# Two drains on GpSimd inside the expert loop of a fused adaLN, recurrent and mixture-of-experts kernel

**Profile.** The page is one execution under the profiler, slowest core; times in us unless marked ns, Lnnn a source line. Parts: engine busy times, 40 slices in busy tenths (PEclk is TensorE's granted clock), DMA queues, the critical chain, the costliest instruction groups (busy, mean ns, idle before and its releaser), DMA issues.

```text
span 282.0 us, 4509 instructions
## 1 busy us (share of the span) xinstructions
PE 263.5 (93%) x1593; PEld 219.6 (78%) x1594; DVE 196.7 (70%) x459; ACT 174.0 (62%) x295; POOL 126.8 (45%) x104
## 2 busy tenths in 40 slices
PE   6978999899999999999999799999999999999970
PEld 2664645366688788877588699999999999999970
DVE  3489589929947777879945879776858576766520
ACT  4148679676189336980868667939486684939100
POOL 8022503000051302358274538686674838394751
PEclk9979999999999999999999999999999999999996
DMA  6990000000003858235176679859392948437232
GB/s 191 379 334 1 2 1 0 0 2 0 0 2 104 273 160 169 30 113 205 62 248 211 162 210 231 260 164 289 95 310 58 329 113 272 121 58 186 28 38 37
DMA packets 32838, 38.40 MB, mean 136 GB/s; under 512 B 7964, under 2 KB 28444, under 8 KB 32796
## 3 DMA queue, kind: packets, MB, share of 16 engines
q1 hardware_dynamic: 27184, 30.56, 35.0%
q0 software_dynamic: 4928, 7.44, 11.8%
q10 hardware_dynamic: 700, 0.07, 0.2%
HBM read 32.10 MB, written 8.90 MB: 145 GB/s over the span
## 4 chain that ended last, share of the span: by engine, by line
PE 61%; DVE 14%; ACT 7%; DMA 6%; issue 5%; POOL 4%; POOLq 1%; SPq 0%; DVEq 0%; ACTq 0%
PE bank L1008 18%; PE bank L1051 12%; PE bank L691 9%; PE bank L616 4%; PE bank L788 4%; POOL x_rows L2070 2%; PE bank L1045 2%; PE bank L1044 2%; DMA x_rows<-h_rows,slot_b 2%; PE bank L995 2%; DVE u L1577 2%; PE bank L627 2%; DVE xhat L1480 1%; PE bank L635 1%; ACT tmp L1233 1%
## 5 line engine op out<-in xcount | busy, mean ns | idle before, releaser
L2111 POOL DMA_INDIRECT out_x<-y_tok,meta x24 | 52.5, 2186 | 34.2 <-DVE y_tok L1938 22.9
L1051 PE MATMUL bank<-w_hi,own 128*128 128x256 f32 x256 | 48.8, 284 | 0.2 <-issue 0.2
L1377 ACT ACTIVATE own_raw<-bank,b1c 128x320 f32<-128x320 f32 x64 | 33.4, 532 | 15.7 <-PE bank L1008 12.4
L1920 DVE TENSOR_TENSOR own<-own_raw,own 128x256 fp32r<-128x256 f32 x64 | 27.1, 424 | 22.5 <-issue 11.5
L1051 PEld LDWEIGHTS bank<-w_hi,own 128*128 128x128 f32 x256 | 41.1, 191 | 0.7 <-issue 0.4
L1008 PE MATMUL bank<-xe_hi,w_hi 128*128 128x320 f32 x128 | 40.0, 313 | 1.5 <-ACT xe_hi L1368 1.0
L1008 PE MATMUL bank<-xe_hi,w_lo 128*128 128x320 f32 x128 | 39.5, 309 | 0.0
L1008 PE MATMUL bank<-xe_lo,w_hi 128*128 128x320 f32 x128 | 39.5, 309 | 0.0
L1051 PE MATMUL bank<-w_lo,own 128*128 128x256 f32 x128 | 36.2, 283 | 0.0
L2101 POOL DMA_INDIRECT gb_rows<-gb_table,meta x24 | 24.9, 1038 | 12.6 <-issue 6.7
L1383 ACT ACTIVATE own<-own_raw 128x320 fp32r<-128x320 f32 x64 | 29.7, 481 | 0.0
(11 more groups left out here) (248 smaller groups left out, 607.7 us busy)
## 6 DMA issues: line engine op xcount, KB each, us to landing
e_raw<-in_L_ffn_w SPq DMA_DIRECT2D x16, 1024.0 KB
x_rows<-in_L_attn_x SPq DMA_DIRECT2D x1, 2560.0 KB
xe_tok<-x_rows SPq DMA_DIRECT2D x7, 256.0 KB
raw_m<-in_L_attn_up_W SPq DMA_DIRECT2D x2, 768.0 KB, 9.7
x_tok<-in_L_attn_x SPq DMA_DIRECT2D x2, 512.0 KB, 5.3
out_x<-x_tok SPq DMA_DIRECT2D x1, 1024.0 KB, 5.4
xe_tok<-x_rows SPq DMA_DIRECT2D x7, 128.0 KB
wmod<-in_L_wmod SPq DMA_DIRECT2D x1, 768.0 KB, 11.7
```

Of the source, the lines that this page charges most:

```text
L1051: ins = nc.tensor.matmul(bank[b][0:n, 0:D], l, r, start=False, stop=(c == KE - 1 and t == 2))
L1377: nc.scalar.activation(own_raw[:, f % 4, :], bank[b][:, 0:CAP], ACT.Gelu, bias=b1c[:, g:g + 1]).then_inc(drained[b], 1)
L1920: nc.vector.tensor_tensor(own_lo[e % 2][:, f, :], own_raw[:, f % 4, 0:whole], own_hi[e % 2][:, f, 0:whole].bitcast(F32), ALU.subtract)
L2111: nc.gpsimd.indirect_dma_start(out_rows, bass.IndirectOffsetOnAxis(ap=ids[0:n, e, k, E:E + 1], axis=0), y_tok[e % 2][0:n, k, :], None, com ...
```

**Old kernel.**

| what | us |
|---|---|
| median of three runs | 284.87 |
| the profiled execution: time | 283.8 |
| the profiled execution: span | 282.0 |
| TensorE busy | 263.5 (93%) |
| VectorE busy | 196.7 (70%) |
| ScalarE busy | 174.0 (62%) |
| GpSimd busy | 126.8 (45%) |
| of it the adds to the output (L2111), 24 instructions | 52.5 |
| of it the gathers of gates (L2101), 24 instructions | 24.9 |

**Reference program.**

```python
h = _layernorm(x) * (1 + ca) + sa
x = x + ga * _L0_attn_ref(h, ...)           # RMS norm, conv, RG-LRU, gated MLP
h = _layernorm(x) * (1 + cb) + sb
x = x + gb * _L0_ffn_ref(h, ...)

def _moe_forward(hidden_states, gate_w, w1, b1, w2, b2):     # E = 8, TOP_K = 2, F = 1024
    tokens = hidden_states.reshape(-1, h)
    router_probs = softmax(tokens @ gate_w)
    top_w, top_idx = top_k(router_probs, TOP_K)
    cw[t, top_idx] = top_w / sum(top_w)
    for e in range(E):
        hmid = gelu(tokens @ w1[e] + b1[e], approximate=False)
        combined += cw[:, e:e + 1] * (hmid @ w2[e] + b2[e])
    return combined + hidden_states
```

**Patch.** GpSimd's program gets two drains. The first stands behind the gathers for experts 0 and 1, ahead of the wait for the output's base. The second stands in the loop over the experts, in the pass of expert 4, behind the gather for expert 6. Nothing else changes.

```diff
                 gather_gb(0)
                 gather_gb(1)
+
+                nc.gpsimd.drain()
                 pool.wait_ge(base_in, 16)
                 for e in range(E):
                     add_y(e)
                     if e + 2 < E:
                         gather_gb(e + 2)
+                    if e == E - 4:
+                        nc.gpsimd.drain()
```

**Effect.** Change in run time: -0.93%.

The kernel takes 281.32 us with the two drains (median of 20 runs, 278.36 to 286.63), against 284.65 us without them in the same comparison (20 runs, 282.02 to 286.31). The ratio is 0.9907, 95% interval 0.9878 to 0.9936: some 2.65 us off, between 1.8 and 3.5. Ratios, here and in the experiments, leave disturbed executions out, so they aren't quite those of the medians.

The account below looks back on a forecast made before the run. TensorE sets the pace through the experts, then the last experts' adds, and GpSimd's closing drain the very end; 284.87 - 2.8 us off that drain = 282.1 us, 8 times in 10 between 280.9 and 285.0.

Parts of the forecast that it names:

- The end of the program belongs to GpSimd's closing drain: Program close: GpSimd's drain ends 3.3 us behind the last landing, read as work for 64 indirect DMAs.
- Its price: Closing drain's work per indirect DMA since the start: some 50 ns from the landing or 90 ns from the last instruction.
- the larger price: Closing drain, some 90 ns per DMA from GpSimd's last instruction: done before the landing, so all 3.2 us go.
- the smaller price: Closing drain, some 50 ns per DMA from the landing: 0.6 us for 12 DMAs left, so 2.7 us go.
- The forecast gain of 2.8 us: Whole kernel: 2.8 us taken off the close, 284.87 to 282.1 us.
- The second new drain fits its gap of 4.21 us: Pass of expert 4: 30 DMAs, 1.6 to 2.7 us; waiting for its gather may delay expert 5's adds under 1 us.
- The first new drain takes 1.1 to 2.0 us: Ahead of the base: the drain covers 22 DMAs (16 scatters, 6 gathers) within 4.41 us of idle time.
- The way to the other side: Drains have fixed length: the close stays 7.78 us, a new one outlasts its gap, giving 286 us; slower by over 1%: 0.05.
- The strongest rival: GpSimd's drains, raised in the follow-ups: the first drain behind indirect DMAs pays 3.1 us once, whatever their number; no chance given.

**Why the prediction was right, and where its sizes missed.**

The main cause of the gain: GpSimd's drain at the close of the program waits for the landing of GpSimd's indirect DMAs, and its length grows with the number of them issued since the drain before it. Before the change it had 64 to settle, ended 5.85 us behind the last add and 3.3 us behind SyncE's arrival at the close, and the program waited for it alone. With 52 of them settled earlier it ends 2.73 us behind the last add, some 2.2 of which are the landing. The 3.12 us between the two are the gain in the traces; the timed runs show 2.65 (1.8 to 3.5). The table has all drains that were run, in order of the DMAs they covered; one kernel had the first drain moved to right behind the 16 scatters and a third one in the pass of expert 5, behind the gather for expert 7. The landing is that of the last indirect DMA ahead of the drain, at the close read from the end of SyncE's wait for the adds:

| indirect DMAs covered | where | us from the last instruction to the drain's end | of it us behind the landing |
|---|---|---|---|
| 6 | close, with a third drain added | 2.68 | 0.3 |
| 6 | pass of expert 5, the third drain | 2.67 | 0.3 |
| 12 | close, after the change | 2.73 | 0.5 |
| 12 | close, second drain alone | 2.71 | 0.5 |
| 16 | behind the scatters, first drain moved there | 5.42 | 1.0 |
| 22 | ahead of the base, after the change | 6.36 | 1.1 |
| 22 | ahead of the base, first drain alone | 6.04 | 1.2 |
| 30 | pass of expert 4, after the change | 3.10 | 1.3 |
| 36 | pass of expert 4, first drain moved behind the scatters | 3.19 | 1.5 |
| 42 | close, first drain alone | 3.99 | 1.7 |
| 46 | close, 18 gathers left out, no new drain | 4.29 | 2.2 |
| 52 | pass of expert 4, second drain alone | 4.85 | not recorded |
| 64 | close, before | 5.85 | 3.5 |
| 64 | close, 18 gathers cut to 16 rows, no new drain | 5.77 | 3.5 |

Behind the landing the drain ends some 40 to 60 ns later for each DMA, in every row from 6 to 64 that has the landing. At 6 and 12 the landing is most of the time: SyncE's wait for it passes 2.3 us behind the last add after the change (276.5 - 274.25), and 2.4 with the third drain. That the rows don't matter is shown by the last line: 1632 rows fewer in the same 64 DMAs changed it by 0.08 us. The Trainium skill, in "DMA: Bandwidth & Descriptors", section "Anatomy of one DMA — SWDGE (gpsimd) path", puts some 2 us of fixed time on each such DMA, most of it for the receipt that the data has landed. The 2.3 us from the last add's end to its landing are near that; the 5.2 us of the last gather ahead of the first new drain are not, and there the measurement decides.

Point by point, as the prediction had it:

- The end of the program belongs to GpSimd's closing drain, and 3.3 us of it are work for the indirect DMAs. Right, with 3.5 us behind the landing itself (281.78 - 278.3): leaving 18 of the 64 out, with no drain added, cut the drain by 1.56 us.
- Its price is 50 ns each from the landing or 90 ns from the last instruction. The prediction left this open. The first covers every drain whose landing is recorded: 40 to 60 ns for each DMA. The second fits from 36 on (89 to 95 ns), but not at 16 and 22, where it gives 1.4 and 2.0 us: the landing came 4.4 and 5.2 us after the last instruction, and the drain still took 1.0 and 1.1 us more. Neither is exact: from 42 to 64 the drain grows by some 80 ns for each further DMA, from whichever point it is counted. Whether part of the work runs while the landing is awaited stays open.
- By the larger price the closing drain would be done before the landing and 3.2 us would go; by the smaller one 2.7. It wasn't done before the landing: with 12 DMAs left it ends 0.48 us behind it, near the 0.6 of the smaller price. In the trace 3.12 us went, 3.0 of them behind the landing. The forecast gain of 2.8 us is 0.15 above the ratio's 2.65; the forecast time of 282.1 us is 0.8 above the measured median. The stated range, 280.9 to 285.0 us, also held the case of no change, so it is the ends of the drains, and not the total, that bear the mechanism out.
- The second new drain fits its gap of 4.21 us and may push the adds of expert 5 back. It took 3.10 us, above the 1.6 to 2.7 forecast, 1.3 of them behind the landing of its gather, and pushed nothing.
- The first new drain takes 1.1 to 2.0 us in an idle stretch of 4.41 us. This step failed. It took 6.36 us, 6.04 in the run with it alone, for 22 DMAs, and the first add of the experts waited 7.25 us in place of 4.41. What was left out of the term is that a drain also waits for its DMAs to land, which the prediction allowed for at the second drain and at the close, but not here. The last of the gathers ahead of it landed at 168.87 us, 5.2 us after its end, and the drain ended 1.1 us behind that; with the first drain alone it was 1.2 us. With no drain there that gather was as late, 6.0 us from its start to its landing, so the drain didn't cause it. With the first drain moved behind the 16 scatters it ended 0.85 us after SyncE had seen them land. Why this gather landed so late wasn't tested.
- The way to the other side was a drain that outlasts its gap and pushes the adds back to the end. The first half of it happened with the first drain. The delay died out by the adds of expert 2, which wait 4.20 us for VectorE with or without it; TensorE sets the pace there. The prediction counted on the gap to hold this drain, so that the overrun cost nothing was in part luck.

The strongest rival, a price paid once by the first drain behind any indirect DMA, would have explained the long first drain and the short ones behind it. With the first drain alone the close would have taken 2.7 us; it took 3.99.

The first drain adds nothing at the close: without it the closing drain takes 2.71 us in place of 2.73. The kernel then took 282.31 us against 285.4 (ratio 0.9856 from four runs; its interval, 0.9776 to 0.9937, contains the 0.9907 of both drains, and is too wide to tell one from two).

**What to carry to other kernels.**

Look at what the last engine does after its last instruction: it is counted as idle in the busy table and shows only among the closing instructions. Where GpSimd has issued many indirect DMAs and its closing drain ends behind the last landing, a drain late in a stretch in which GpSimd waits anyway takes the work off the end; with 12 left the landing makes up most of the closing drain, and a third drain, which left 6, only brought it from 0.5 to 0.3 us behind the landing. Place it by idle time and by what is in flight: it lasts until those just issued have landed, and here some 40 to 60 ns longer for each DMA since the last drain.

**What was not expected of the hardware.**

- A drain on GpSimd waits for the landing of its indirect DMAs: 5.42 us behind 16 scatters, ended 0.85 us after SyncE saw them land; 6.36 us behind six gathers, the last of which landed 1.1 us before the drain's end; about 2.7 us for 6 DMAs, behind gathers and behind adds alike.
- The drains of the program's close differ widely by engine: 13 ns on SyncE, 42 on VectorE, 68 on TensorE's queue, 80 on ScalarE, and on GpSimd 5.85 us of its recorded 7.78 lie behind the last instruction. The Trainium skill, in "VectorE: DVE Perf Modes", section "The DRAIN you can't avoid", gives about 12 ns for the boilerplate drains of a program's preamble and postamble, on all five engines. If these closing drains are counted among them, SyncE's agrees, the other four are longer, and the measurement decides.
